# Silu in one step, low-rank up products in six banks, output projections in ScalarE's banks, PV in two groups a batch

## The diff under test

Silu becomes one ScalarE instruction in place of a sigmoid on ScalarE and a product on VectorE. The S units use both bank pairs in turn from the first unit of round 8 on. The output projections of batches 0 to 4 go to the ring of T banks, one unit later. PV of a batch is issued in two groups (kinds 0 and 1 behind unit 3, kinds 2 to 4 behind unit 1 of the next batch). The feed-forward up products use six banks in turn, and their order among the other products is changed.

```diff
-    if _m < S_LAST:
-        S_ORDER.append(("S", _m + LEAD))
-        if _u == 3 and _i >= 1:
-            S_ORDER.append(("out", _i - 1))
...
+    if _u == 4 and 1 <= _i < 6:
+        T_ORDER.append(("out", _i - 1))
...
-S_EARLY = LEAD + 1
+S_EARLY = 7
...
+L_BANK = [0, 1, 0, 1, 0, 0, 0]
...
-        late_ps, H_ps, Y_ps, Q_ps = bank[0:2], bank[2:6], bank[6], bank[7]
+        late_ps, H_ps, Y_ps, Q_ps = bank[0:2], bank[1:7], bank[0], bank[7]
...
-            def sigmoid_up(b, p):
+            def silu_of_up(b, p):
                 act.wait_ge(up_done, b + 1)
+                wait(act, hid_done, b - 1)
...
-                    nc.scalar.activation(sig_up[p][:, cols], up_ps[p][:, cols], ACT.Sigmoid,
-                                         bias=wexp[b][:, BU0 + h:BU0 + h + 1]).then_inc(sig_done, 1)
+                    nc.scalar.activation(silu_up[p][:, cols], up_ps[p][:, cols], ACT.Silu,
+                                         bias=wexp[b][:, BU0 + h:BU0 + h + 1]).then_inc(silu_done, 1)
...
-            def silu(b, p):
-
-                dve.wait_ge(sig_done, 2 * b + 2)
-                for h in range(HC):
-                    cols = slice(h * SEQ, (h + 1) * SEQ)
-                    nc.vector.scalar_tensor_tensor(out=silu_up[p][:, cols], in0=up_ps[p][:, cols],
-                                                   scalar=wexp[b][:, BU0 + h:BU0 + h + 1], in1=sig_up[p][:, cols],
-                                                   op0=ALU.add, op1=ALU.mult).then_inc(silu_done, 1)
...
             def ff_up(u, f):
...
-                    pe.wait_ge(gelu_done, n - 3)
+                    pe.wait_ge(gelu_done, n - 5)
...
                 if u == 3:
                     pv(i, 0)
-                if u == 4:
                     pv(i, 1)
-                if u == 0 and i >= 1:
+                if u == 1 and i >= 1:
                     pv(i - 1, 2)
-                if u == 1 and i >= 1:
                     pv(i - 1, 3)
                     pv(i - 1, 4)
-                if u == 3 and 1 <= i < 6:
-                    s_free(("out", i - 1))
-                    out_project(i - 1, s_bank(("out", i - 1))[:, 0:SEQ]).then_inc(s_done, 1)
...
+                if u == 4 and 1 <= i < 6:
+                    x = ("out", i - 1)
+                    t_free(x)
+                    out_project(i - 1, T_ps[T_AT[x] % 3][:, 0:SEQ]).then_inc(t_done, 1)
...
-            ff_down(0)
-            ff_up(2, 2)
+            ff_rank(1)
             ff_up(2, 3)
-            ff_rank(1)
-            ff_up(3, 0)
+            for f in range(3):
+                ff_up(3, f)
             ff_down(1)
-            for f in range(1, NF):
-                ff_up(3, f)
-            for u in (2, 3):
-                ff_rank(u)
-                ff_down(u)
+            ff_rank(2)
+            ff_up(3, 3)
+            ff_down(2)
+            ff_rank(3)
+            ff_down(3)
```

More of the change, by code:

```diff
@@ L156, in adaln_attention_ffn @@
         Y = [sb(f"Y{j}", [128, 512]) for j in range(2)]
-        sig_up, silu_up, hidden = PB[0], PB[1], PB[2]
+        silu_up, hidden = PB[1], PB[2]
         P4 = [qk32[0], qk32[1], rest[0], rest[1]]
@@ L202, in adaln_attention_ffn @@
         top_done, expert_done = sem("top_done"), sem("expert_done")
-        up_done, gate_done, sig_done, silu_done, hid_done, down_done, c_taken = map(
-            sem, ("up_done", "gate_done", "sig_done", "silu_done", "hid_done", "down_done", "c_taken"))
+        up_done, gate_done, silu_done, hid_done, down_done, c_taken = map(
+            sem, ("up_done", "gate_done", "silu_done", "hid_done", "down_done", "c_taken"))
         qkmm_done, vmm_done, qk32_done, v_taken, hi_done, rest_done, mid_done, low_done = map(
@@ L411, in _ @@
                 if k < B:
-                    sigmoid_up(k, k % 2)
+                    silu_of_up(k, k % 2)
                 if k == 2:
@@ L442, in take_out @@
             def take_out(i):
-                act.wait_ge(s_done, S_AT["out", i] + 1)
+                n = T_AT["out", i]
+                act.wait_ge(t_done, n + 1)
                 wait(act, x1_done, i - 1)
-                nc.scalar.activation(out_sb[i % 2][:, :], s_bank(("out", i))[:, 0:SEQ], ACT.Identity, bias=A("bf"))\
+                nc.scalar.activation(out_sb[i % 2][:, :], T_ps[n % 3][:, 0:SEQ], ACT.Identity, bias=A("bf"))\
                     .then_inc(out_taken, 1)
@@ L451, in gelu @@
                     act.wait_ge(q_done, u - 1)
-                nc.scalar.activation(H[u % 2][f], H_ps[f], ACT.Gelu_apprx_tanh, bias=F("b1")[:, f:f + 1])\
+                nc.scalar.activation(H[u % 2][f], H_ps[(NF * u + f) % 6], ACT.Gelu_apprx_tanh, bias=F("b1")[:, f:f + 1])\
                     .then_inc(gelu_done, 1)
@@ L563, in _ @@
             for k in range(B + 1):
-                if k < B:
-                    silu(k, k % 2)
                 if k == S_FROM + 3:
@@ L584, in late @@
                 dve.wait_ge(late_done, L_AT[x] + 1)
-                return late_ps[L_AT[x] % 2]
+                return late_ps[L_BANK[L_AT[x]]]
             def take_p(u):
@@ L598, in _ @@
                     turn_back(i - 1)
-                if m == S_LAST + 1:
+                if m == 32:
                     take_p(0)
-                elif m == S_LAST + 2:
+                elif m == 33:
                     take_p(1)
                     residual(5, late(("out", 5))[:, 0:SEQ])
-                elif m == S_LAST + 3:
+                elif m == 34:
                     take_p(2)
-                elif m == S_LAST + 7:
+                elif m == 38:
                     residual(6, late(("out", 6))[:, 0:SEQ])
@@ L708, in s_free @@
                     pe.wait_ge(s_taken, of + 1)
-                elif kind == "max":
+                else:
                     pe.wait_ge(mrow0_done, 1)
-                else:
-                    pe.wait_ge(out_taken, of + 1)
             def t_free(x):
@@ L729, in t_read @@
                     pe.wait_ge(t_taken, of + 1)
+                elif kind == "max":
+                    pe.wait_ge(mrow_done, of)
                 else:
-                    pe.wait_ge(mrow_done, of)
+                    pe.wait_ge(out_taken, of + 1)
             def mask(side, ps, kind, a):
@@ L858, in late @@
                     pe.wait_ge(s_taken, ALL)
-                    pe.wait_ge(out_taken, 5)
                 else:
-                    kind, of = L_ORDER[n - 2]
+                    kind, of = L_ORDER[n - 2 if n < 5 else n - 1]
                     if kind == "P":
@@ L865, in late @@
                         pe.wait_ge(x1_late, of - 4)
-                return late_ps[n % 2]
+                return late_ps[L_BANK[n]]
             def low_rank(u):
@@ L909, in ff_up @@
                 pe.wait_ge(p_taken, u + 1)
-                if u == 0 and f < 2:
+                if n == 0:
+                    pe.wait_ge(p_taken, 3)
+                elif n < 3:
                     pe.wait_ge(s_taken, ALL)
-                    pe.wait_ge(out_taken, 5)
-                elif u == 0:
+                elif n < 6:
                     for x in T_ORDER[-3:]:
@@ L916, in ff_up @@
                 else:
-                    pe.wait_ge(gelu_done, n - 3)
+                    pe.wait_ge(gelu_done, n - 5)
                 rows = slice(32 * f, 32 * f + 32)
-                nc.tensor.matmul(H_ps[f], F("v1")[rows, :], P4[u][rows, :],
+                nc.tensor.matmul(H_ps[n % 6], F("v1")[rows, :], P4[u][rows, :],
                                  start=True, stop=True).then_inc(h_done, 1)
@@ L936, in ff_down @@
                 if u == 0:
-                    for x in T_ORDER[-3:]:
-                        t_read(x)
+                    pe.wait_ge(p_taken, PAIRS)
                 else:
@@ L950, in _ @@
                     pv(i, 0)
-                if u == 4:
                     pv(i, 1)
-                if u == 0 and i >= 1:
+                if u == 1 and i >= 1:
                     pv(i - 1, 2)
-                if u == 1 and i >= 1:
                     pv(i - 1, 3)
                     pv(i - 1, 4)
-                if u == 3 and 1 <= i < 6:
-                    s_free(("out", i - 1))
-                    out_project(i - 1, s_bank(("out", i - 1))[:, 0:SEQ]).then_inc(s_done, 1)
                 if u == 2 and i + 1 < B:
                     turn_max(i + 1)
-                if m == S_LAST + 1:
+                if u == 4 and 1 <= i < 6:
+                    x = ("out", i - 1)
+                    t_free(x)
+                    out_project(i - 1, T_ps[T_AT[x] % 3][:, 0:SEQ]).then_inc(t_done, 1)
+                if m == 32:
                     low_rank(0)
-                if m == S_LAST + 2:
+                if m == 33:
                     low_rank(1)
                     out_project(5, late(("out", 5))[:, 0:SEQ]).then_inc(late_done, 1)
-                if m == S_LAST + 3:
+                if m == 34:
                     low_rank(2)
-                if m == S_LAST + 7:
+                if m == 38:
                     out_project(6, late(("out", 6))[:, 0:SEQ]).then_inc(late_done, 1)
```

(25 more changed lines are left out.)

## What the kernel has to compute

```python
hidden = silu(x @ wu[e].T + bu[e]) * (x @ wg[e].T + bg[e])   # e = argmax(cond) of the batch
c   = hidden @ wd[e].T + bd[e]
q, k, v = c @ Wq + bq, c @ Wk + bk, c @ Wv + bv              # 16 heads of 8
p   = softmax(q @ k.T / sqrt(8) + alibi)                     # 8 heads look back, 8 forward
x1  = x + (p @ v) @ Wf + bf
P   = (x1 @ W_base.T + b_base + 2 * lora(x1, cond)) @ U1     # rank 32
y   = x1 + gelu(P @ V1 + b1) @ U2 @ V2 + b2
```

## The kernel as it stood

| what | value |
|---|---|
| median of 3 runs | 147.19 us (147.14 to 147.75) |
| profiled execution: time, span | 147.15 us, 145.3 us |
| mean granted TensorE clock | 0.996 |
| PE (TensorE) busy | 125.8 us, 87% |
| DVE (VectorE) busy | 91.2 us, 63% |
| ACT (ScalarE) busy | 84.3 us, 58% |
| POOL (GpSimd) busy | 49.0 us, 34% |
| chain that ended last | PE 52%, DVE 28%, issue 9%, DMA 5% |

### One profiled run, no edit

One profiled execution on the slowest core, in us unless ns is written; L12 is line 12 of the kernel. 1 busy time (PEld: TensorE's weight loads), 2 busy tenths in 40 slices (PEclk: granted clock), 3 DMA queues, 4 the chain that ended last, 5 costly groups with the idle time before them and its releaser, 6 DMA issues.

```text
span 145.3 us, 5436 instructions
## 1 busy us (share of the span) xinstructions
PE 125.8 (87%) x2332; PEld 82.5 (57%) x2332; DVE 91.2 (63%) x157; ACT 84.3 (58%) x164; POOL 49.0 (34%) x90
## 2 busy tenths in 40 slices
PE   6679999989897575898998989899999989899770
PEld 2257887757574464684767757575757645322210
DVE  1045654676968689797997979799753432243341
ACT  3025595636184366676867767686774679745500
POOL 8981753682545737023221412322240010100000
PEclk9999999999999999999999999999999999999998
DMA  3999835898570000071442516200000000001111
GB/s 76 300 352 324 319 83 147 249 217 183 143 193 5 5 2 5 20 174 43 103 125 50 144 43 168 58 5 7 7 5 5 7 0 5 0 0 72 72 72 72
DMA packets 15351, 14.01 MB, mean 96 GB/s; under 512 B 1248, under 2 KB 13024, under 8 KB 15200
## 3 DMA queue, kind: packets, MB, share of 16 engines
q1 hardware_dynamic: 14896, 12.75, 31.7%
q10 hardware_dynamic: 432, 0.92, 2.0%
HBM read 6.19 MB, written 1.05 MB: 50 GB/s over the span
## 4 chain that ended last, share of the span: by engine, by line
PE 52%; DVE 28%; issue 9%; DMA 5%; SPq 2%; ACT 1%; POOLq 0%; POOL 0%
DVE mx L532 8%; PE pair L641 5%; PE bank L845 5%; DVE mx L523 5%; PE bank L660 5%; PE pair L742 4%; PE bank L675 3%; PE pair L752 3%; PE bank L941 3%; PE bank L669 3%; DVE mx L534 3%; PE bank L651 3%; PE pair L874 3%; DVE OT L546 3%; DMA wexp<-in_wexp_dram 3%
## 5 line engine op out<-in xcount | busy, mean ns | idle before, releaser
L434 ACT ACTIVATE PB<-bank 128x512 f32<-128x512 f32 x80 | 43.3, 593 | 15.6 <-PE bank L752 15.3
L752 PE MATMUL pair<-stack 62*64 62x64 bf16 (+3 forms) x512 | 26.2, 230 | 0.0
L742 PE MATMUL pair<-cb 64*64 64x128 bf16 (+1 forms) x192 | 18.9, 246 | 7.7 <-DVE mx L523 2.7
L752 PE MATMUL bank<-stack 64*64 64x64 bf16 (+3 forms) x512 | 25.6, 229 | 0.0
L845 PE MATMUL bank<-PB,vaug 128*32 128x64 f32 (+3 forms) x512 | 23.8, 305 | 0.0
L527 DVE TENSOR_REDUCE mx<-pair 128x4 f32<-128x1024 f32 x16 | 19.6, 1222 | 4.6 <-PE pair L752 4.6
L742 PE MATMUL bank<-cb 64*64 64x128 bf16 (+1 forms) x192 | 19.6, 247 | 0.5 <-ACT PB L434 0.5
L752 PEld LDWEIGHTS pair<-stack 62*64 62x64 bf16 x512 | 18.7, 106 | 0.0
L752 PEld LDWEIGHTS bank<-stack 64*64 64x64 bf16 x512 | 18.3, 106 | 0.0
L742 PEld LDWEIGHTS pair<-cb 64*64 64x64 bf16 x192 | 8.8, 105 | 15.4 <-issue 5.5
L532 DVE TENSOR_REDUCE mx<-pair 128x4 f32<-128x768 f32 x16 | 15.0, 936 | 2.0 <-PE pair L752 1.3
(11 more groups left out here) (84 smaller groups left out, 208.7 us busy)
## 6 DMA issues: line engine op xcount, KB each, us to landing
stack<-parts SPq DMA_DIRECT2D x48, 128.0 KB, 2.9
wexp<-in_wexp_dram SPq DMA_DIRECT2D x7, 386.5 KB, 5.8
out_dram<-Y SPq DMA_DIRECT2D x4, 256.0 KB, 2.5
xT<-in_xT_dram ACTq DMA_DIRECT2D x2, 256.0 KB, 4.2
stack<-in_qc_dram SPq DMA_DIRECT2D x4, 128.0 KB, 3.4
stack<-in_kc_dram SPq DMA_DIRECT2D x4, 128.0 KB, 3.6
xT<-in_xT_dram SPq DMA_DIRECT2D x1, 512.0 KB, 6.6
pf<-in_pf_dram SPq DMA_DIRECT2D x1, 455.0 KB, 6.5
```

Source lines behind the costliest of these rows:

```text
L434: nc.scalar.activation(PB[kind][1 - k][:, :], T_ps[n % 3], ACT.Exp).then_inc(t_taken, 1)
L742: nc.tensor.matmul(out, C("twice", rows)[:, 64 * c:64 * c + 64], tri.rearrange("p (n s) -> p n s", n=1).broadcast_to([64, 2 * blocks, 64]) ...
L752: return nc.tensor.matmul(ps[64 * c:64 * c + 64, at:at + 64 * w], s[rows, head, x, 64 * block:64 * block + 64], s[rows, head, 1 - x, seen] ...
```

## Forecast, written ahead of the run

TensorE was taken to bound most of the kernel, with its idle time to be won: 2.1 + 1.2 + 2.0 + 0.9 + 0.5 + 0.3 = 7.0 us, giving 140.2 us, between 138.2 and 143.4.

## On the chip

Change in run time: -4.8%.

| what | before | after |
|---|---|---|
| median | 147.47 us (4 runs, 147.14 to 149.47) | 140.62 us (4 runs, 139.10 to 141.01) |
| ratio, 95% interval | | 0.9523 [0.9432, 0.9615] |
| profiled execution: time, span | 147.15, 145.3 us | 140.69, 138.9 us |
| mean granted TensorE clock of it | 0.996 | 0.982 |

The ratios leave out executions over 1.5% above the fastest of the same kernel.

A forecast was written before the change was run, and what follows sets the result against it.

The forecast's parts named there:

- Expert rounds 5 to 7: Expert rounds 5 to 7: silu wholly on ScalarE starts VectorE's reduction 0.8 us earlier, ending TensorE's wait; 0.7 us a round, 2.1 us.
- Round 8: Expert round 8: two bank pairs instead of one shared pair overlap TensorE's idle time with VectorE's work; 1.2 us won.
- Attention, the projection: Attention, 60 to 104 us: projection no longer holds a pair, so most TensorE idle time goes; at most 2.6 us, 2.0 taken.
- Attention, PV: Attention: two joins more in each of eight batches, 0.13 us each; at most 2.1 us, 0.9 taken as VectorE nears the bound.
- slower case: Attention: three-kind PV group starves VectorE and exps, adding 4.8 us against 3.3 won in the rounds; 148.7 us, slower's chance 0.04.
- Feed-forward: Tail: an up product fills TensorE's wait on the copy of Q, 0.5 us; gelus no longer hold banks, 0.3 us.
- the filled wait: Tail: an up product fills the 0.81 us for which TensorE waits on the copy of Q; 0.5 us won.
- freer banks: Tail: gelus no longer hold banks; 0.3 us won.

## Looking back

### Why the prediction was right, and where one step was not

Forecast were 140.2 us (138.2 to 143.4); the kernel took 140.62 against 147.47. The main cause of the outcome is that TensorE's waits for VectorE went: silu in one step and a second bank pair in the expert rounds (3.59 us), and the output projection of a batch out of the bank pairs of the S units in attention (2.0 us as the change stands). The rest is the start (0.5 us) and the feed-forward part (0.3 us).

- Expert rounds 5 to 7: the prediction had VectorE's silu product delay the reduction for which TensorE waits, 2.1 us in three rounds. Measured: 18.82 us before, 16.73 after, 2.09 won; with the two-step silu alone put back it is 18.82 again, and TensorE's wait of 0.65 us for the reduction is back in the same place. Right in mechanism and size.
- Round 8: a second pair lets the next unit be filled while the last is reduced, forecast 1.2 us. Measured 1.50, from 6.45 to 4.95; with one pair put back 6.39. A little more than forecast: with one pair the first unit also waits, 1.13 us, for the copy of the maxima to leave the shared pair.
- Attention, the projection: forecast 2.0 us of idle time. With the projection alone back in the pair, the stretch from batch 0 to batch 7 took 57.61 us against 55.65: 1.96. Right, though it would have won 2.92 with PV left in four groups (57.62 against 54.70). With the projection in the pair TensorE waits 0.5 us a batch for a reduction to free the bank pair of a unit behind it, and the chain that ends last runs through VectorE; with the projection in the ring these waits are gone.
- Attention, PV: this step failed. The prediction priced each join of two PV groups at 0.13 us, from groups of 0.57 and 1.01 us, and took 0.9 us for all. The price was right: from the start of a group to the start of what follows, a join saves 0.14 us (1.44 us for three kinds together, 0.57 and 1.01 apart). What failed is the step from TensorE's work to the time of the kernel. With PV alone put back to four groups the stretch between batches 0 and 7 was 0.95 us shorter at full clock, 54.70 us against 55.65 to 55.69 in four kernels with two groups and the projection in the ring of T banks (medians 139.71 and 140.62 us, with overlapping intervals). In four batches two groups saved 1.09 us of PV and lost 1.42 us elsewhere: TensorE waited 0.8 us for the DMA that brings the maxima of the next batch, whose loop takes 4.0 us however PV is grouped, and 0.7 us for exps, as units without PV between them come faster than ScalarE takes them. In the last three batches it stood idle for 1.07 us more, 0.9 of it for exps. The prediction named this starving as its slower case, at 4.8 us; it was there, and the net loss was one fifth of that.
- Feed-forward: forecast 0.5 us for the filled wait and 0.3 for freer banks. This term was mis-sized. At full clock the part from the last transpose to the last result tile takes 19.53 us with the old part put back and 17.56 with the new one, 1.97 won: 0.81 for the wait, and 1.13 because the up products now go in fuller groups, and one up product alone takes 1.12 us and four side by side 1.14. Of this 1.63 us were given back in the profiled execution, as the clock fell to half for low-rank and rank products, for which the prediction had no term; 0.31 was left. The one execution at a mean clock of 0.994 took 139.10 us.
- Not in the sum: 0.48 us before round 5, of which 0.28 is an expert weight that landed earlier (first product at 9.22 instead of 9.50 us). No run isolates it.

Between the two profiled executions 6.4 us were won where 7.0 were forecast: 0.9 less in attention (2.03 for 2.9) and 0.5 less in the feed-forward part, against 0.5 more at the start and 0.3 more in round 8. The total is near partly because errors cancelled.

On the side-by-side products: "Different tiles can execute LdWeights and Matmul in parallel", says the Trainium skill, TensorEngine Tiling (Array Packing), Key Properties, of products on separate row groups; by that rule, the trace agrees with 1.14 us for four and 1.12 for one. The same section says that changing the tiling mode drains the array. A join saves two such changes, and the trace has 0.14 us for it; no run shows whether the drain is all of that. On the loop that became a bound, the Trainium skill, DMA: Bandwidth & Descriptors, Anatomy of one DMA, gives about 2.0 us of fixed cost for a transfer issued through GpSimd. This one is issued by SyncE and took 1.95 to 2.00 us on the chain, close to that.

What stays open is why the clock falls in some executions and not in others. In the feed-forward part it fell in the profile of the kernel with the change and of the one with four PV groups, not in those with one bank pair, the two-step silu or the projection in the S pair, whose feed-forward part is the same. Just before, TensorE was busy for 1.55 of 2 us where it fell and for 1.54 with one pair, where it did not. No run was made to isolate it.

### What to carry to other kernels

When several engines are near their bound, read which wait ends last in each stage and price each part of a change by that wait: the terms for silu, bank pair and projection, read so, were within 0.3 us. Read what a group of instructions costs from its start to the start of the next, since busy time hides stalls that overlap. Such a saving is worth nothing once a loop through another engine or a DMA is as long, and long groups of one kind of work starve the engines that feed on the other kind. Free a shared buffer of guests that are read late, and issue narrow products on different row groups next to each other.

### What the runs showed of the hardware

- Up products with 32 rows and 512 fp32 columns on different row groups cost the same alone or four together (1.12 and 1.14 us).
- TensorE's clock fell to half after stretches in which it had gaps (busy 1.55 of 2 us in the kernel with the change, or 2.5 of the 5 us from 49 to 54 us in the one with the projection in the pair and four PV groups), and that cost 1.63 and about 0.9 us. With the projection in the pair and two groups TensorE was busy for the same 2.5 of 5 us at the same place, and the clock stayed at full; and the clock stayed at full behind 1.54 of 2 us in the feed-forward part of the kernel with one bank pair.
- Joining PV products (fp32, 128 rows to 32 columns) that had stood between score products (bf16, 64 by 64) saved 0.14 us of TensorE a join: 1.44 us against 0.57 and 1.01.
- Silu on ScalarE took as long as sigmoid, 470 ns for 128x256, and needed no more table loads (three in both kernels).
